# The first and last turns of a tokeniser's pipeline: other semaphores, a second pair of banks, another order, and a stage boundary that is folded into the next stage

## The chip, the cores and the metric

The kernel is one program on one core of a Trainium2 chip. TensorE (PE) multiplies matrices, VectorE (DVE), ScalarE (ACT) and GpSimd (POOL) work elementwise, SyncE (SP) issues transfers and waits for them; ACT issues transfers too. The engines run side by side and meet at semaphores. The metric is the device time of one launch in microseconds; lower is better. TensorE's clock has two levels, 1.2 and 2.4 GHz.

## What is computed

128 samples pass a convolutional tokeniser and then four more layers (an attention with L1 distances, a routed feed-forward net, a causal attention, a mixture of experts). The change touches the tokeniser and the passage from it to the first attention:

```python
def _L0_tok_ref(x, w1, b1, g1, be1, m1, v1, w2, ..., wq, bq, wk, bk, wv, bv, gamma, w3, b3, g3, be3, m3, v3):
    h = jnp.stack([x[:, :D // 2], x[:, D // 2:]], axis=1)
    h = _maxpool(jax.nn.relu(_bn(_conv1d(h, w1, b1, 1, 1), g1, be1, m1, v1)), 8)
    h = _maxpool(jax.nn.relu(_bn(_conv1d(h, w2, b2, 1, 1), g2, be2, m2, v2)), 4)
    h = _self_attn(h, wq, bq, wk, bk, wv, bv, gamma)
    return _bn(_conv1d(h, w3, b3, 2, 1), g3, be3, m3, v3)
...
h = _L0_tok_ref(x, ...)
h = h + _L0_attn_ref(_layernorm(h, axis=-1), ...)
```

`_bn` is a batch norm with given statistics; its scale g / sqrt(v + eps) is folded into the convolutions' weights at the start of the program.

## The kernel before

`tokenise` works on 16 groups of 8 samples in a software pipeline that is written out by hand. `run(eng, turn)` gives every engine the turns -3 to 17. In turn n TensorE does the first convolution of group c = n + 3 (four steps `first_conv(i)`, two matmuls each into banks 0 and 1, line L728), the second convolution of group f = n + 1 (`second_conv`, L735, banks 2 and 3), the self-attention of group n, the third convolution of m = n - 1 (L812), and the transposes of the layer norm of l = n - 2 (L827). VectorE takes the maximum of 8 out of each first convolution (`first_pool`, L582): `first_conv(i)` waits until both maxima of the step before have left the banks, `pe.wait_ge(pool1[r], c * CH + i)`. Turns -3 and -2 hold nothing but such steps.

When the maxima of a group are complete, ScalarE makes `h1` of them (L663). SyncE then stores `h1` in `tok_bounce` (L387, `keep`), loads the input of the group after next (L374, `load`), waits for the store, and loads it back six times, shifted, as `taps` of the second convolution (L395, `stack`). Groups 0 and 1 of the input are loaded by ScalarE's queue.

At the start SyncE issues 16 small loads on the semaphore `folds` (L381: the norm columns `cols`, `ident`, then the pieces of `w1` and `w2`), eight on `weights` (L383), and 17 of later layers (L399), all on the queue that later carries `tok_bounce` and the inputs. VectorE waits for all 16 `folds`, makes the norms (L458 to L467), and folds them into `w1` and `w2` (L469, L471); then it waits for `weights` and does four further folds (L473 to L477), of which the first two filling turns need none.

In turn 15 TensorE ends with the transposes of group 13 (L827) and those of the next layer's `l1.wq` (L835); turn 16 begins with the transposes of the last softmax (L756), from which the last group's third convolution follows (`probT` on ScalarE, L767, `h3` on VectorE L606, L812).

The last step is `xT` (L701, L702), which SyncE stores in `x_dram` and `half_dram` (L404 to L406, `store`). Then it loads the first pair of samples for the next stage (`fetch_x`, L265 to L267) and waits until every store has landed (L433). `p.end()` (L58 to L62) opens a block of its own in which SyncE clears each semaphore of the stage, between two barriers of all engines. The next stage, `l1_and_routed`, multiplies queries (L1318), adds their bias, and then begins its 64 pairs of samples with tiles on VectorE (L1241) and ScalarE (L1285), which it writes into the same `arena` that holds `xT`.

## Time and profile before

| | us |
|---|---|
| median of three runs | 5706.46 |
| the runs | 5703.04, 5706.46, 5713.29 |
| profiled execution, its own time | 5707.84 |
| its span (first to last instruction) | 5706.1 |

| engine | busy us (share of the span) |
|---|---|
| TensorE | 5382.8 (94%) |
| VectorE | 5140.5 (90%) |
| ScalarE | 5058.2 (89%) |
| GpSimd | 414.4 (7%) |

The tokeniser takes the first 345 us of the span. Shares over the whole span say little about it: read its stretches.

### The profile page before, as it was taken

The numbers are of one execution on the slowest core, as the hardware profiler recorded it, in microseconds if no ns is written. First come the engines' busy times: TensorE is split into PE (matmuls) and PEld (weight loads), VectorE is DVE, ScalarE is ACT, GpSimd is POOL, SyncE is SP. The second block draws the span as 40 slices with busy tenths as digits, with TensorE's granted clock in tenths as the row PEclk, the third lists the DMA queues.
The fourth block names the chain that finished last, engine by engine and source line by source line (L and its number), as shares of the span: only waits on it lengthen the run. The fifth ranks groups of instructions, "written<-read, shape, count | busy, mean of one in ns | idle before, by whom it ended". The sixth has DMA issues, their size and how long they took to land. (4 is left out here: it accounts for less than half of the span.)

```text
span 5706.1 us, 133684 instructions
## 1 busy us (share of the span) xinstructions
PE 5382.8 (94%) x50178; PEld 2212.1 (39%) x50198; DVE 5140.5 (90%) x8868; ACT 5058.2 (89%) x7262; POOL 414.4 (7%) x301
## 2 busy tenths in 40 slices
PE   7979999999999999999999999999999879989878
PEld 3433333333333333333333333333333556666533
DVE  5879999999999999999999999999999758888686
ACT  2579999999999999999999999999999659999844
POOL 1100000000000000000000000000000223333320
PEclk9989999999999999999999999999999989999989
DMA  8912222222222222222222222222222200000000
GB/s 144 153 44 77 69 69 69 65 77 68 69 69 68 75 68 68 69 70 76 68 66 69 76 70 68 67 68 76 69 69 69 69 1 1 0 0 0 1 12 19
DMA packets 402342, 342.67 MB, mean 60 GB/s; under 512 B 64723, under 2 KB 373971, under 8 KB 383955
## 3 DMA queue, kind: packets, MB, share of 16 engines
q1 hardware_dynamic: 401362, 332.86, 23.1%
q8 instruction: 410, 6.72, 0.5%
q10 hardware_dynamic: 384, 1.57, 0.2%
q14 instruction: 186, 1.52, 0.1%
HBM read 181.14 MB, written 153.11 MB: 59 GB/s over the span
## 5 line engine op out<-in xcount | busy, mean ns | idle before, releaser
L1285 ACT ACTIVATE arena<-l_qs,l1w_nxh 128x1024 f32<-128x1024 f32 x3712 | 3899.9, 1145 | 98.0 <-PE banks L1305 94.6
L1305 PE MATMUL banks<-arena,l1w_window 128*32 128x512 f32 x32768 | 3600.1, 594 | 61.2 <-DVE arena L1241 33.2
L1241 DVE TENSOR_SCALAR arena<-l_qs,l1w_xT 128x1024 f32<-128x1024 f32 x4480 | 3088.3, 748 | 84.2 <-PE banks L1305 83.9
L1305 PEld LDWEIGHTS banks<-arena,l1w_window 128*32 128x32 f32 x32768 | 1022.9, 110 | 2493.2 <-issue 2189.1
L1576 ACT ACTIVATE ca_pr<-ca_sc,ca_nmax 128x128 f32<-128x128 f32 x1024 | 396.0, 397 | 14.1 <-DVE ca_nmax L1547 14.1
L119 POOL TENSOR_TENSOR rt_ln_rstd<-rt_ln_var,rt_ln_minus_half 128x8 f32<-128x8 f32 x16 | 26.5, 1654 | 4213.6 <-DVE rt_ln_var L109 4213.6
L1498 POOL TENSOR_TENSOR ca_pr<-ca_pr,ca_tot 128x1024 f32<-128x1024 f32 x128 | 242.9, 1898 | 471.2 <-DVE ca_tot L1525 471.2
L1539 DVE TENSOR_TENSOR ca_sc<-banks,arena 128x1024 f32<-128x1024 f32 x128 | 156.8, 1225 | 104.7 <-PE banks L1633 104.7
L1149 DVE SCALAR_TENSOR_TENSOR banks<-banks,l_xterm,l_terms 128x128 f32<-128x128 f32 x768 | 223.6, 355 | 0.0
L1167 DVE TENSOR_TENSOR l1w_a<-l1w_a,l_den 128x512 f32<-128x512 f32 x256 | 176.2, 688 | 44.8 <-issue 44.8
L1576 ACT ACTIVATION_READ_ACCUMULATOR ca_pr<-ca_sc,ca_nmax 128x1 f32 x1024 | 202.2, 198 | 0.0
L1173 DVE STREAM_TRANSPOSE l_aT<-l1w_a 128x512 f32<-128x512 f32 x256 | 181.1, 708 | 0.1
L1156 DVE TENSOR_REDUCE l_den<-l1w_a 128x4 f32<-128x516 f32 x256 | 175.4, 685 | 3.5 <-ACT l1w_a L1260 3.5
L1260 ACT ACTIVATE l1w_a<-banks 128x512 f32<-128x512 f32 x256 | 150.6, 588 | 18.2 <-DVE banks L1149 18.2
L1588 ACT ACTIVATE ca_prT<-banks 128x1024 f32<-128x1024 f32 x128 | 130.7, 1021 | 38.7 <-PE banks L1701 37.0
L1547 DVE TENSOR_REDUCE ca_nmax<-ca_sc 128x8 f32<-128x1024 f32 x128 | 155.2, 1212 | 1.2
L1140 DVE TENSOR_TENSOR l_v<-banks,l1w_bv 128x1024 f32<-128x1024 f32 x128 | 152.5, 1191 | 0.0
L1633 PE MATMUL banks<-ca_k,ca_q 64*128 64x128 f32 x2048 | 150.2, 287 | 0.9 <-issue 0.9
L1649 PE MATMUL banks<-ca_xT,arena 64*128 64x256 f32 x1024 | 138.4, 390 | 7.0 <-DVE ca_k L1543 3.6
L1683 PE MATMUL banks<-ca_prT,ca_v 128*64 128x128 f32 x2048 | 138.5, 277 | 4.8 <-ACT ca_outT L1594 4.7
L1701 PE MATMUL banks<-arena,ca_pr 128*128 128x128 f32 x1024 | 140.7, 280 | 0.0
L1694 PE MATMUL banks<-arena,ca_xT 64*128 64x512 f32 x256 | 73.2, 649 | 71.2 <-ACT ca_k L1603 36.6
(269 smaller groups left out, 4419.7 us busy)
## 6 DMA issues: line engine op xcount, KB each, us to landing
l_bounce<-l1w_a SPq DMA_DIRECT2D x1024, 64.0 KB, 2.1
l_eT<-l_bounce SPq DMA_DIRECT2D x256, 256.0 KB, 3.2
l_by_query<-l_aT SPq DMA_DIRECT2D x1024, 64.0 KB, 2.5
l_aS<-l_by_query SPq DMA_DIRECT2D x64, 1024.0 KB, 4.9
arena<-tok_bounce SPq DMA_DIRECT2D x96, 128.0 KB, 7.3
l1w_xT<-l_x SPq DMA_DIRECT2D x128, 64.0 KB, 4.0
arena<-in_x_rows_dram SPq DMA_DIRECT2D x56, 128.0 KB, 4.8
tok_bounce<-tok_h SPq DMA_DIRECT2D x16, 257.0 KB, 3.9
```

Source lines behind the costliest of these rows:

```text
L1140: nc.vector.tensor_tensor(v[:, b, :], PS[:, 4 + 2 * b:6 + 2 * b, :].rearrange("p a c -> p (a c)"), bv[:], ALU.add).then_inc(s.v, 1)
L1149: nc.vector.scalar_tensor_tensor(out=logits, in0=logits, scalar=xterm[:, bank, c:c + 1], in1=terms[:, c // 2], op0=ALU.subtract, op1=ALU.add)\
L1156: nc.vector.tensor_reduce(den[:, slot, :], a[:, slot, :, 0:T + 1], AX.X, ALU.add).then_inc(s.total, 1)
L1167: nc.vector.tensor_tensor(e, e, spread(den[:, slot, :], 2, T), ALU.mult).then_inc(s.norm, 1)
L1173: nc.vector.transpose(aT[:, slot].rearrange("p a (c k) -> p c a k", c=QUADS), a[:, slot, :, 0:T].rearrange("p c (a r) -> p c a r", r=32)). ...
L1241: nc.vector.tensor_scalar(tiles[:, m, c, :], qs[:, j, :], xT[:, j, 0, key:key + 1], 0.0, ALU.subtract, ALU.max).then_inc(s.tile_vector, 1)
L1285: nc.scalar.activation(tiles[:, m, c, :], qs[:, j, :], ACT.Abs, scale=0.5, bias=nxh[:, j, key:key + 1]).then_inc(s.tile_scalar, 1)
L1305: mm = nc.tensor.matmul(PS[32 * c:32 * c + 32, bank % 2, :], window[:, hh, BANK_QUADS - 1 - kq:BANK_QUADS - 1 - kq + 32], tiles[:, m, :, h ...
L1498: nc.gpsimd.tensor_tensor(pr[:, b], pr[:, b], spread(tot[:, e], 2, TOK), ALU.mult).then_inc(s.norm, 1)
L1539: nc.vector.tensor_tensor(sc[:, e], PS[:, 2:4, :].rearrange("p a (h t) -> p (a h) t", t=TOK), spread(mask[:], 1, HEADS), ALU.add).then_inc ...
L1547: nc.vector.tensor_reduce(nmax[:, e], sc[:, e], AX.X, ALU.max, negate=True).then_inc(s.nmax, 1)
L1576: last = nc.scalar.activation(pr[:, (b + 1) % CG, c, :], sc[:, e, c, :], ACT.Exp, bias=nmax[:, e, c:c + 1], accum_out=tot[:, e, c:c + 1])
```

## The change

1. `cols` and `ident` have a semaphore of their own, `norm_cols`; the norms wait for these two alone. The other 14 loads stay on `folds`, every second of them on ScalarE's queue, ahead of the input's 12. The fold of `w1` waits for them.
2. The four further folds (`later_folds`) stand behind VectorE's turn -3.
3. In turns -3 and -2 (`filling`) the first convolution's steps go in turn to banks 0, 1 and 4, 5, and a step waits for the maxima of the step before the last.
4. The transposes that stood at the end of turn 15 (`x_transposes`, `query_transposes`), and the copies of them (`x_copies`), stand in turn 16, behind the last softmax's transposes and `probT`.
5. `fetch_x` stands ahead of the last five stores; SyncE waits for no store at the end. `stored` is waited for in the next stage: by VectorE and ScalarE ahead of their first tiles, by SyncE behind pair 0.
6. `p.end()` of the tokeniser is gone; its semaphores are cleared with those of the next stage, at that stage's end.

```diff
-        s = p.sems(LN_SEMS + "folds weights veps root scale rows folded shift0 shift merged edges_a edges_b warm "
+        s = p.sems(LN_SEMS + "norm_cols folds weights veps root scale rows folded shift0 shift merged edges_a edges_b warm "
...
+        def filling(n):
+
+            return isinstance(n, int) and n < -1
+
+        def conv1_bank(n, i):
+
+            return 4 * (i % 2) if filling(n) else 0
+
+        def not_last(n):
+
+            return not isinstance(n, int) or n != GROUPS - 1
...
-                for dst, src in loads[:first]:
+                for dst, src in loads[:2]:
+                    sp.dma_start(dst, src).then_inc(s.norm_cols, 16)
+                for dst, src in loads[2:first:2]:
                     sp.dma_start(dst, src).then_inc(s.folds, 16)
...
+                sp.wait_ge(stored[0], 48)
+                fetch_x(sp, x_dram, half_dram, l1, 0, 0)
                 for n in range(GROUPS - BEHIND, GROUPS):
                     sp.wait_ge(s.xT, n + 1)
                     store(n, n % 2)
-                sp.wait_ge(stored[0], 48)
-                fetch_x(sp, x_dram, half_dram, l1, 0, 0)
-                for j in range(2):
-                    sp.wait_ge(stored[j], 24 * GROUPS)
...
-                dve.wait_ge(s.folds, 16 * first)
+                dve.wait_ge(s.norm_cols, 32)
...
+                dve.wait_ge(s.folds, 16 * (first - 2))
...
-                dve.wait_ge(s.weights, 16 * (len(loads) - first))
-                nc.vector.tensor_tensor(wk[:], wk2[:, 0, 0:D], wk2[:, 1, 0:D], ALU.add).then_inc(s.merged, 1)
-                nc.vector.tensor_tensor(bk[:], bqk[:, 1:2], bqk[:, 2:3], ALU.add).then_inc(s.merged, 1)
-                nc.vector.tensor_tensor(gbv[:], gamma[:], bv[:], ALU.mult).then_inc(s.merged, 1)
-                w3v = w3[:].rearrange("p b t c -> p (b t) c")
-                nc.vector.tensor_tensor(w3v, w3v, spread(PS[:, 2, 0:P], 1, 8), ALU.mult).then_inc(s.folded, 1)
-                dve.wait_ge(s.merged, 3)
+                def later_folds():
+                    dve.wait_ge(s.weights, 16 * (len(loads) - first))
+                    nc.vector.tensor_tensor(wk[:], wk2[:, 0, 0:D], wk2[:, 1, 0:D], ALU.add).then_inc(s.merged, 1)
+                    nc.vector.tensor_tensor(bk[:], bqk[:, 1:2], bqk[:, 2:3], ALU.add).then_inc(s.merged, 1)
+                    nc.vector.tensor_tensor(gbv[:], gamma[:], bv[:], ALU.mult).then_inc(s.merged, 1)
+                    w3v = w3[:].rearrange("p b t c -> p (b t) c")
+                    nc.vector.tensor_tensor(w3v, w3v, spread(PS[:, 2, 0:P], 1, 8), ALU.mult).then_inc(s.folded, 1)
+                    dve.wait_ge(s.merged, 3)
...
+                    if isinstance(n, int) and n == -3:
+                        later_folds()
...
+                for dst, src in loads[3:first:2]:
+                    nc.scalar.dma_start(dst, src).then_inc(s.folds, 16)
...
+                    if there(n - 1) and not there(n):
+                        x_copies(n - 3, 1 - j, (n + 2) // 2)
...
-                pe.wait_ge(s.folds, 16 * first)
+                pe.wait_ge(s.norm_cols, 32)
...
-                            pe.wait_ge(pool1[r], c * CH + i)
+                            pe.wait_ge(pool1[r], count(c * CH + i - (1 if filling(n) else 0)))
                         for r in range(2):
-                            nc.tensor.matmul(PS[:, r, :], w1[live[r], :], xin[live[r], 1 - j, i * 512:(i + 1) * 512],
+                            nc.tensor.matmul(PS[:, conv1_bank(n, i) + r, :], w1[live[r], :], xin[live[r], 1 - j, i * 512:(i + 1) * 512],
...
+                        x_transposes(n - 1)
+                        query_transposes()
...
-        p.end()
+        l1.mine.extend(p.mine)
...
+                for j in range(2):
+                    sp.wait_ge(given.stored[j], 24 * GROUPS)
+                for j in range(2):
+                    dve.wait_ge(given.stored[j], 24 * GROUPS)
+                for j in range(2):
+                    act.wait_ge(given.stored[j], 24 * GROUPS)
```

SyncE at the tokeniser's end. Before, the last store, the fetch, the end of the block with the wait for both `stored`, and the block of 57 clears (L62; ISA is a clear):

```order
L404 DMA l_x<-arena 128x4x128 [waits tok_xT]
L405 DMA l_x<-arena 64x4x128
L406 DMA l_half<-arena 128x4x128
L265 DMA l1w_xT<-l_x 128x128 [waits tok_stored0]
L266 DMA l1w_xT<-l_x 128x128
L267 DMA l1w_nxh<-l_half 128x128
L377 UNCONDITIONAL_BRANCH [waits tok_stored1,tok_stored0]
L59 UNCONDITIONAL_BRANCH [waits barrier_Pool_Activation_PE_DVE_SP_release]
L62 ISA x57
L58 UNCONDITIONAL_BRANCH
L1059 UNCONDITIONAL_BRANCH [waits barrier_Pool_Activation_PE_DVE_SP_release]
L265 DMA l1w_xT<-l_x 128x128 [waits l1_v_psum]
```

After, from the same store:

```order
L420 DMA l_x<-arena 128x4x128 [waits tok_xT]
L421 DMA l_x<-arena 64x4x128
L422 DMA l_half<-arena 128x4x128
L391 UNCONDITIONAL_BRANCH
L1092 UNCONDITIONAL_BRANCH [waits barrier_Pool_Activation_PE_DVE_SP_release]
L267 DMA l1w_xT<-l_x 128x128 [waits l1_v_psum]
L268 DMA l1w_xT<-l_x 128x128
L269 DMA l1w_nxh<-l_half 128x128
```

The fetch now stands 15 rows further up, ahead of the five last stores; the clears are gone from here. At the next stage's end SyncE has, before, then after:

```order
L1058 UNCONDITIONAL_BRANCH
L59 UNCONDITIONAL_BRANCH [waits barrier_Pool_Activation_PE_DVE_SP_release]
L62 ISA x69
L58 UNCONDITIONAL_BRANCH
L59 UNCONDITIONAL_BRANCH [waits barrier_Pool_Activation_PE_DVE_SP_release]
```

```order
L1091 UNCONDITIONAL_BRANCH
L60 UNCONDITIONAL_BRANCH [waits barrier_Pool_Activation_PE_DVE_SP_release]
L63 ISA x127
L59 UNCONDITIONAL_BRANCH
L60 UNCONDITIONAL_BRANCH [waits barrier_Pool_Activation_PE_DVE_SP_release]
```

58 clears more stand there: the tokeniser's 57 and the new `norm_cols`.

TensorE behind the third convolution of turn 15, before:

```order
L812 MATMUL banks<-tok_h,tok_w 128x256 x7
L827 MATMUL banks<-tok_ident,tok_ln_xn 128x128 [waits tok_done,tok_ln_done]
L827 MATMUL banks<-tok_ident,tok_ln_xn 128x128 x3
L835 MATMUL banks<-l1w_ident,l1w_wq 128x128 [waits tok_pool1_1,tok_pool1_0,l1w_folded]
L835 MATMUL banks<-l1w_ident,l1w_wq 128x128 x7
L756 MATMUL banks<-tok_ident,tok_prob 128x128 [waits tok_norm]
L756 MATMUL banks<-tok_ident,tok_prob 128x128 x7
L767 MATMUL banks<-tok_probT,tok_vT 64x128 [waits tok_done,tok_v,tok_probT]
L767 MATMUL banks<-tok_probT,tok_vT 64x128 x7
```

After (L770 is `x_transposes`, L779 `query_transposes`, L799 the softmax's transposes, L813 the product with the values):

```order
L858 MATMUL banks<-tok_h,tok_w 128x256 x7
L799 MATMUL banks<-tok_ident,tok_prob 128x128 [waits tok_norm]
L799 MATMUL banks<-tok_ident,tok_prob 128x128 x7
L770 MATMUL banks<-tok_ident,tok_ln_xn 128x128 [waits tok_done,tok_ln_done]
L770 MATMUL banks<-tok_ident,tok_ln_xn 128x128 x3
L779 MATMUL banks<-l1w_ident,l1w_wq 128x128 [waits tok_pool1_1,tok_pool1_0,l1w_folded]
L779 MATMUL banks<-l1w_ident,l1w_wq 128x128 x7
L813 MATMUL banks<-tok_probT,tok_vT 64x128 [waits tok_done,tok_v,tok_probT]
L813 MATMUL banks<-tok_probT,tok_vT 64x128 x7
```

The softmax's eight transposes moved ahead of twelve others, which now stand between them and the product.

## Rows read from the trace of the kernel before

**Rows 1.** The page's group list, its costliest group: busy us, mean ns | idle before.
```profile
L1285 ACT ACTIVATE arena<-l_qs,l1w_nxh 128x1024 f32<-128x1024 f32 x3712 | 3899.9, 1145 | 98.0 <-PE banks L1305 94.6
```

**Rows 2.** Busy time of each engine by stretch; last: granted clock, DMA share, GB/s.
```profile
15.00:28.50 13.50, 6.86 (x18) 2.93 (x18) 5.75 (x16) 0.00 (x0) 2.28 (x5) 1.00 1.05 375
...
28.50:35.00 6.50, 3.62 (x10) 1.07 (x8) 2.58 (x4) 0.43 (x1) 4.70 (x3) 1.00 0.06 15
...
150.00:250.00 100.00, 92.09 (x686) 49.99 (x684) 87.07 (x138) 54.94 (x164) 11.46 (x7) 1.00 0.99 155
```

**Rows 3.** Timeline of the start, compute: start us, us, what, idle before and releaser.
```profile
16.25 0.17 DVE L458 TENSOR_SCALAR tok_veps<-tok_cols 128x3 f32<-128x3 f32 x1 [15.00 <-DMA tok_w<-in_c_w_dram]
...
20.29 2.08 PE L728 MATMUL banks<-arena,tok_w 48*128 48x512 f32 x4 [0.89 <-DVE tok_w L471]
...
20.66 1.22 DVE L477 TENSOR_TENSOR tok_w<-tok_w,banks 128x1024 f32<-128x1024 f32 x1
...
25.97 1.29 DVE L582 TENSOR_REDUCE tok_h1raw<-banks 128x64 f32<-128x512 f32 x2 [2.23 <-PE banks L728]
...
34.57 0.72 ACT L663 ACTIVATE tok_h<-tok_h1raw,tok_shift 128x512 f32<-128x512 f32 x1 [26.07 <-DVE tok_h1raw L582]
...
48.49 2.08 PE L728 MATMUL banks<-arena,tok_w 48*128 48x512 f32 x4 [1.44 <-DVE tok_h1raw L582]
```

**Rows 4.** Timeline of the start, DMA issues and the first wait on the last of them.
```profile
1.29 5.69 ACTq L374 DMA_DIRECT2D arena<-in_x_rows_dram  x12
...
1.71 6.94 SPq L381 DMA_DIRECT2D tok_w<-in_c_w_dram  x14
...
21.59 0.34 SPq L399 DMA_DIRECT2D rtw_ids<-in_route_id_dram  x1
...
30.23 0.72 POOL L209 TENSOR_TENSOR rtw_ws<-rtw_ws,rtw_ident 128x256 f32<-128x256 f32 x1 [11.38 <-DMA rtw_ids<-in_route_id_dram]
...
35.70 2.75 SPq L374 DMA_DIRECT2D arena<-in_x_rows_dram  x6
...
39.39 2.67 SPq L395 DMA_DIRECT2D arena<-tok_bounce  x6
```

**Rows 5.** Time to landing: L374 issued 1 to 7 us, L374 issued 38 to 39.
```profile
DMA to landing us min/median/max: 3.4/6.6/8.9
...
DMA to landing us min/median/max: 5.9/5.9/5.9
```

**Rows 6.** Timeline of the end of turn 15 and of turn 16.
```profile
316.34 1.23 DVE L629 TENSOR_TENSOR tok_prob<-tok_prob,tok_total 128x1024 f32<-128x1024 f32 x1
...
318.23 1.11 PE L827 MATMUL banks<-tok_ident,tok_ln_xn 128*128 128x128 f32 x4 [4.03 <-DVE tok_ln_xn L114]
...
320.84 1.91 PE L756 MATMUL banks<-tok_ident,tok_prob 128*128 128x128 f32 x8
...
323.87 1.09 PE L767 MATMUL banks<-tok_probT,tok_vT 128*64 128x128 f32 x16 [1.11 <-ACT tok_probT L656]
```

**Rows 7.** Timeline of the boundary behind tokenise.
```profile
338.77 0.62 SPq L406 DMA_DIRECT2D l_half<-arena  x1
...
345.67 1.98 PE L1318 MATMUL banks<-l1w_xT,l1w_wq 64*64 64x128 f32 x32 [9.11 <-PEq L58]
...
349.03 23.18 ACT L1285 ACTIVATE arena<-l_qs,l1w_nxh 128x1024 f32<-128x1024 f32 x22 [3.35 <-DVE l_qs L1117]
```

**Rows 8.** SP's own waits from 300 to 350 us: in total, times, longest.
```profile
SPq L433 <- DMA l_half<-arena: 0.6, 1, 0.6
```

**Rows 9.** Timeline of the two later stage boundaries.
```profile
4629.43 0.69 DVE L920 TENSOR_TENSOR h<-h,arena 128x512 f32<-128x512 f32 x1
...
4634.44 0.10 POOL L1490 MEMSET ca_ln_minus_half<- 128x4 f32 x1 [18.25 <-SPq L1487]
...
5414.73 0.42 DVE L1554 TENSOR_TENSOR h<-h,banks 128x256 f32<-128x256 f32 x1
...
5418.02 1.28 ACT L1924 ACT_TABLE_LOAD   x1 [8.63 <-PEq L58]
```

More of the change, by code:

```diff
@@ L48, in sem @@
     def sem(self, name):
[L49 removed]
+        s = self.sem_ctx.enter_context(self.nc.semaphore(f"{self.name}_{name}"))
         self.mine.append(s)
@@ L257, in l1_weights @@
     x_in = [p.sem(f"x_in{j}") for j in range(2)]
-    return named(wq=wq, wv=wv, bv=bv, fan=fan, fan_b=fan_b, ident=ident, wk_rows=wk_rows,
+    stored = [p.sem(f"stored{j}") for j in range(2)]
+    return named(ctx=ctx, stored=stored, wq=wq, wv=wv, bv=bv, fan=fan, fan_b=fan_b, ident=ident, wk_rows=wk_rows,
                  wk_cols=wk_cols, bq=bq, loads=loads, loaded=loaded, window=window, wall=wall, qsum=qsum, qsum_b=qsum_b,
@@ L283, in tokenise @@
     with ExitStack() as ctx:
-        p = Part(nc, ctx, "tok")
+        p = Part(nc, ctx, "tok", l1.ctx)
         w1 = p.sb("w1", [P, P])
@@ L696, in turn @@
                         last.then_inc(s.done, 1)
[L697 to L702 removed]
+                    if there(l) and not_last(n):
+                        x_copies(l, j, loaded)
                 run(act, turn)
@@ L737, in second_conv, with x_transposes, query_transposes @@
                             mm.then_inc(conv2[o], 1)
+                    def x_transposes(n):
+                        pe.wait_ge(s.ln_done, n - 1)
+                        if there(n - 1):
+                            pe.wait_ge(s.done, n)
+                        for g in range(GP):
+                            mm = nc.tensor.transpose(PS[:, 4, g * TOK:(g + 1) * TOK],
+                                                     ln.xn[:, 2 * g:2 * g + 2, :].rearrange("p b w -> p (b w)"), ident[:])
+                        mm.then_inc(s.x_psum, 1)
+                    def query_transposes():
+                        pe.wait_ge(given.folded, FOLDS)
+                        for r in range(2):
+                            pe.wait_ge(pool1[r], GROUPS * CH)
+                        for hh in range(HEADS):
+                            mm = nc.tensor.transpose(PS[:, hh // 4, (hh % 4) * P:(hh % 4 + 1) * P], l1.wq[:, hh, :], l1.ident[:])
+                        mm.then_inc(given.wqT_psum, 1)
                     def energy(a):
@@ L758, in turn @@
                         mm.then_inc(s.pT, 1)
+                    if there(n - 1) and not there(n):
+                        x_transposes(n - 1)
+                        query_transposes()
                     if there(c):
@@ L821, in turn @@
                         second_conv(1)
-                    if there(l):
-                        pe.wait_ge(s.ln_done, l + 1)
-                        if there(m):
-                            pe.wait_ge(s.done, n)
-                        for g in range(GP):
-                            mm = nc.tensor.transpose(PS[:, 4, g * TOK:(g + 1) * TOK],
-                                                     ln.xn[:, 2 * g:2 * g + 2, :].rearrange("p b w -> p (b w)"), ident[:])
-                        mm.then_inc(s.x_psum, 1)
-                    if isinstance(n, int) and n == 15:
-                        pe.wait_ge(given.folded, FOLDS)
-                        for r in range(2):
-                            pe.wait_ge(pool1[r], GROUPS * CH)
-                        for hh in range(HEADS):
-                            mm = nc.tensor.transpose(PS[:, hh // 4, (hh % 4) * P:(hh % 4 + 1) * P], l1.wq[:, hh, :], l1.ident[:])
-                        mm.then_inc(given.wqT_psum, 1)
+                    if there(l) and not_last(n):
+                        x_transposes(n)
                     if isinstance(n, int) and n == 16:
```

23 lines of the change are left out of this document (12 added, 11 removed).

## The prediction

> **What bounds the kernel now.** I read the list of groups first: the costliest group is ScalarE's tiles of the first attention, 3899.9 us with 98.0 us of idle time in front of all of them [rows 1]. Nothing of the change touches that stage's inner work, so the kernel gets shorter only by what the stage's first tile starts earlier, less what is added behind its last one. The question is therefore the path through the tokeniser's 345 us. The table of stretches splits it in three. From 150 to 250 us TensorE is busy for 92.09 of 100 us and VectorE for 87.07 [rows 2]: the middle turns are full, and the change leaves them alone. The start is not: from 15 to 28.5 us VectorE works for 5.75 us of 13.5 [rows 2]. The timeline of the start shows why. VectorE's norms begin at 16.25 and waited 15.00 us for the last piece of `tok_w`; the first convolution runs at 20.29. From there to 48.49 stand eight identical steps, each 2.08 us of matmuls and 1.29 us of maxima one behind the other: (48.49 - 20.29) / 8 = 3.53 us a step [rows 3]. At the other end stands the boundary, where TensorE stands still for 9.11 us [rows 7].
>
> **Part 1: norms and small loads.** The norms leave the path, since `cols` and `ident` are the first two loads of the queue. What is left is the weights' pieces and the input. SP's 14 loads took 6.94 us to issue, 0.50 each; ScalarE's 12 took 5.69, 0.47 each [rows 4]. The last piece was issued at 8.2 and released VectorE at 16.25 [rows 3]: 8.1 us. With half of them on each queue the last is issued at 4.7, and with the same 8.1 us it is there at 12.8 at the latest. The input pays: seven issues stand ahead of it, 7 x 0.50 = 3.5 us. Its first load landed 3.4 us after 1.29, at 4.7, its last 8.9 us after 6.5, at 15.4 [rows 4, 5]: 0.97 us from one to the next, the sixth at 9.6. Moved by 3.5 us the sixth, which completes group 0, lands at 13.1. First convolution at 13.1 instead of 20.29, so -7.2 us here. From both sides: if the pieces meet less traffic and the input loses nothing, 10; if the input's transfers now share with SP's big weights from the start, 15.
>
> **Part 2: two bank pairs.** A step no longer waits for its predecessor's maxima; 1.29 us of maxima fit beside 2.08 us of matmuls, so a step costs 2.08 us. `h1` of group 0 began 34.57 - 20.29 = 14.28 us after the first step; now 14.28 - 3 x (3.53 - 2.08) = 9.9 us after it, at 23.0 instead of 34.57. `later_folds` costs VectorE 1.22 us for the big one [rows 3] and about as much as 0.2 us for each of three tiny ones, 1.9 us by estimate. VectorE has 0.8 us to spare in each step, so some 0.5 us of it shows; TensorE is ready for turn -1 at 13.1 + 7 x 2.08 + 3.53 + 0.5 = 31.7. It waits for `weights`; before they had landed by 20.66, and VectorE arrives there only at 22.7.
>
> **What is late next.** Turn -1 needs the input of group 2, and SyncE issues it behind `keep`, which waits for `h1`. Before, these transfers met empty queues: the DMA share is 1.05 until 28.5 us and 0.06 from there to 35 [rows 2], `h1` came at 34.57, `tok_bounce` had landed at 39.39, and the last of group 2's loads, issued at 38.0, landed 5.9 us later at 43.9 [rows 3 to 5], 4.6 us ahead of its use. Now `h1` comes at 23.0, in the middle of the weights' transfers. The row on the last of these tells what such a queue costs: a load of 64 numbers, issued at 21.59, released POOL at 30.23, 8.6 us [rows 4]. The weights' bytes do not change, and the input's start 3.5 us later while the small pieces fill most of that gap, so I let the engines come free at 29.2, 0.7 us later than before. `tok_bounce` then lands some 3.5 us behind that, at 32.7 (before, 3.7 us behind the first issue of L374), and group 2's input 4.5 us behind it, at 37.2. So turn -1 begins at 37.2, not 31.7: 48.49 - 37.2 = **-11.3 us** for parts 1 and 2 together, and every later turn moves by the same, for the inputs of group 3 are wanted a whole turn later.
>
> The Trainium skill, "DMA: Bandwidth & Descriptors", section "Queues, rings and completion order", says that an engine consumes a ring's descriptors in order and takes turns only between rings; by it `tok_bounce` stands behind all of SP's weights, and the sum is the one above. The row of 8.6 us agrees. Without such an order (the first rival) it would be 5 us more. The same page, section "Issuing engines are not separate DMA queues", says that issuing from two engines saves only the sequencer's time. By it the ACT half of the loads gives the pieces 3.5 us and takes as much from the input; the landing rows before can't contradict it.
>
> **Part 3: the order in turns 15 and 16.** The last softmax was ready at 316.34 + 1.23 = 317.57, and its transposes ran at 320.84, behind two groups of others; the product with the values began at 323.87 [rows 6]. Now the transposes come first, 1.91 us, then 1.11 us of L827's kind and eight more for `wq`, taken as 1.91 again, for those still stand ahead of the product: 317.6 + 4.9 = 322.5, **-1.35 us**. `probT` on ScalarE is ready before that. If the transposes for `wq` overlap more, -2; if TensorE is at its lower level longer, 0.
>
> **Part 4: the boundary.** SP's last store was issued by 338.77 + 0.62 = 339.39; then it issued the fetch, waited 0.6 us for the stores, and the next stage's first matmuls ran at 345.67, its first ScalarE tile at 349.03 [rows 7, 8]. The two later boundaries price the clears: 4634.44 - 4630.12 = 4.32 us with 69 clears, 5418.02 - 5415.15 = 2.87 us with 43 [rows 9], so 0.056 us a clear and 0.47 us for the rest. With no clears and the fetch landed long ago, the matmuls start at 339.39 + 0.47 + 0.2 = 340.1: -5.6 us. VectorE and ScalarE then wait for the stores; these had landed when SP's wait ended, by the same prices at 345.67 - 0.2 - 0.47 - 57 x 0.056 = 341.8, and the first tile is due at 340.1 + 3.36 = 343.4, so the wait is covered by 1.6 us; without that cover it costs what it lasts. The clears aren't saved, they are moved: 58 x 0.056 = +3.2 us at the next stage's end, where all engines wait as here. Net **-2.4 us**.
>
> **The sum.** -11.3 - 1.35 - 2.4 = -15.05 us, against the profiled execution's own 5707.84: 5692.8. The median of the runs shown is 1.4 us lower, which gives 5691.4. I say **5692**.
>
> **The rivals.** The edge between no change and a gain is 0.2%, 11.4 us, about what a measurement of this kernel can tell: 5695.0.
>
> - *No queue in front.* The weights are through earlier, or `tok_bounce` passes them. Group 2's input is there 43.9 - 34.57 = 9.3 us after `h1`, at 32.3; turn -1 then begins 16.2 us earlier than before, in all -20: 5688. For it speaks that TensorE would be ready at 31.7; against it the 8.6 us of the tiny load. 0.20.
> - *The input pays more.* With SP's weights beside it from 5 us on, the sixth load lands at 15 and the engines come free at 32. Turn -1 begins at 40.0 (32 + 3.5 + 4.5), -8.5, in all -12: 5696. For it speaks the share of 1.05, so that any byte moved forward pushes another back. 0.18.
> - *The transfers bound the middle.* Their share from 150 to 250 us is 0.99 [rows 2]. If they and not the engines set a turn's length, an earlier start of the engines is given back there, and only parts 3 and 4 stay: 5704. Against it stand TensorE's 92 us of 100. 0.07.
> - *Slower.* `later_folds` waits on VectorE for `weights`, and all maxima are queued behind it; before, the same wait delayed nothing but itself. It is free while the weights land before 31.7 - 22.7 behind the cover of group 2's input, that is by about 28; each us later costs one. At 43 the gain is gone, at 55 the kernel is 0.2% slower, 5718. The rows have everything landed by 30.23. 0.03.
> - The clock or something else unnamed makes the filling turns no shorter: 5699 to 5705. 0.02.
>
> **How the numbers follow.** The forecast has 0.50 and by itself 5688 to 5696 (first step between 10 and 15, engines free between 28 and 30.5, part 3 between 0 and -2). The range is 5686 to 5699: it takes in the two rivals beside it and leaves out 0.12. Faster by over 0.2%: 0.44 of the forecast's 0.50, the first rival's 0.20, 0.07 of the second's 0.18, together 0.71. Slower 0.03. The rest, 0.26, is within 0.2%.
>
> **What would show it.** In the timeline of the changed kernel: the norms at about 5 us; the first convolution at 13 and eight steps of about 2 us, with an idle TensorE between the eighth and turn -1; `tok_bounce` landing over 8 us after its issue instead of under 4; the following turns as long as before; the product with the values some 5 us behind the softmax; no gap of 5 us at the boundary, but one of 7.5 us at the end of the next stage. I am wrong if turn -1 begins at 32 or at 40, if the middle turns get longer, or if the first tile waits for the stores.

## The result, and the profile after

| | before | after |
|---|---|---|
| median, 18 runs each, us | 5714.24 | 5700.18 |
| the runs | 5703.04 to 5719.55 | 5694.89 to 5707.59 |
| profiled execution, its own time | 5707.84 | 5701.0 |
| its span | 5706.1 | 5699.3 |

The ratio is 0.9976 with a 95% interval of 0.9970 to 0.9982: faster by 14.1 us, and by more than the 0.2% that I had set as the edge. My forecast was 5692 (-15.05 us) with a range of 5686 to 5699, and 5700.18 lies outside it. Two things are in that miss. The kernel before has a median of 5714.24 in these 18 runs, where three runs had given 5706.46, so a difference that was forecast almost as measured landed 8 us too low. And the difference itself is right only as a sum: two of its terms were wrong by 3.2 and 1.7 us with opposite signs, which is luck. One execution of the kernel before, among those beside the part kernels below, took 22459 us at a mean granted clock of 0.66 and is left out of every figure here.

The two profiled executions differ by 6.8 us only, less than half of the medians' difference. How much of a trace is this run's and how much the kernel's is therefore part of the question, and for it I took further profiles of both kernels.

The costliest group, as on the page of the kernel before [rows 1], is unchanged work:

```profile
L1324 ACT ACTIVATE arena<-l_qs,l1w_nxh 128x1024 f32<-128x1024 f32 x3712 | 3901.5, 1144 | 94.8 <-PE banks L1344 91.4
```

The timeline of the start, to be read against [rows 3] and [rows 4] (start, duration, engine, line, what, idle before and its releaser):

```profile
0.80 3.65 ACTq L662 DMA_DIRECT2D tok_w<-in_c_w_dram  x7
...
3.37 0.17 DVE L472 TENSOR_SCALAR tok_veps<-tok_cols 128x3 f32<-128x3 f32 x1 [2.12 <-DMA tok_ident<-in_ident_dram]
...
4.49 6.77 ACTq L388 DMA_DIRECT2D arena<-in_x_rows_dram  x12
...
15.26 10.81 PE L754 MATMUL banks<-arena,tok_w 48*128 48x512 f32 x24 [8.74 <-issue]
...
24.10 0.73 ACT L691 ACTIVATE tok_h<-tok_h1raw,tok_shift 128x512 f32<-128x512 f32 x1 [11.32 <-DVE tok_h1raw L598]
...
24.83 0.44 SPq L415 DMA_DIRECT2D rtw_ids<-in_route_id_dram  x1
...
25.32 0.34 SPq L403 DMA_DIRECT2D tok_bounce<-tok_h  x1
...
33.90 0.72 POOL L210 TENSOR_TENSOR rtw_ws<-rtw_ws,rtw_ident 128x256 f32<-128x256 f32 x1 [27.93 <-DMA rtw_ids<-in_route_id_dram]
...
35.51 2.67 SPq L411 DMA_DIRECT2D arena<-tok_bounce  x6
...
40.50 2.08 PE L754 MATMUL banks<-arena,tok_w 48*128 48x512 f32 x4 [9.99 <-DMA arena<-in_x_rows_dram]
```

The norms are off the path: 3.37 in place of 16.25. The first convolution is at 15.26 in place of 20.29, and the eight steps are through 15 us later in place of 28: `h1` stands at 24.10 where it stood at 34.57. The store of it is issued at 25.32 and has landed at 35.51, 10.2 us later. From 30.51 on TensorE stands still for 9.99 us, and what ends the wait is group 2's input (L388, issued from 25.70 on, behind the store). Turn -1 begins at 40.50 where it began at 48.49.

The stretches, with TensorE's busy time first and last the granted clock, the transfer engines' share and GB/s; the middle of the tokeniser is as it was [rows 2]:

```profile
1.00:4.00 3.00, 0.00 (x0) 0.00 (x0) 0.32 (x4) 0.00 (x0) 1.18 (x3) 1.00 0.23 52
4.00:7.00 3.00, 1.62 (x6) 1.36 (x6) 0.65 (x4) 0.00 (x0) 1.97 (x5) 1.00 0.60 112
...
28.50:35.00 6.50, 2.01 (x6) 0.37 (x2) 2.58 (x4) 0.00 (x0) 1.04 (x2) 1.00 1.12 347
150.00:250.00 100.00, 92.12 (x684) 49.41 (x676) 87.36 (x139) 57.70 (x180) 9.82 (x6) 1.00 0.99 155
```

The end of the tokeniser, against [rows 6] and [rows 7]:

```profile
311.31 1.23 DVE L645 TENSOR_TENSOR tok_prob<-tok_prob,tok_total 128x1024 f32<-128x1024 f32 x1
312.59 1.09 PE L799 MATMUL banks<-tok_ident,tok_prob 128*128 128x128 f32 x8 [3.44 <-DVE tok_prob L645]
...
313.52 0.60 PE L770 MATMUL banks<-tok_ident,tok_ln_xn 128*128 128x128 f32 x4
313.72 1.02 ACT L682 ACTIVATE tok_probT<-banks 128x1024 f32<-128x1024 f32 x1 [1.95 <-PE banks L799]
...
313.96 1.04 PE L779 MATMUL banks<-l1w_ident,l1w_wq 128*128 128x128 f32 x8
...
314.92 1.09 PE L813 MATMUL banks<-tok_probT,tok_vT 128*64 128x128 f32 x16
...
329.83 0.62 SPq L422 DMA_DIRECT2D l_half<-arena  x1
...
331.04 1.99 PE L1357 MATMUL banks<-l1w_xT,l1w_wq 64*64 64x128 f32 x32 [3.42 <-PEq L391]
...
334.50 3.23 ACT L1324 ACTIVATE arena<-l_qs,l1w_nxh 128x1024 f32<-128x1024 f32 x3 [3.43 <-DVE l_qs L1152]
```

And the end of the first attention, against [rows 9]:

```profile
4616.85 0.69 DVE L953 TENSOR_TENSOR h<-h,arena 128x512 f32<-128x512 f32 x1
4625.47 0.10 POOL L1529 MEMSET ca_ln_minus_half<- 128x4 f32 x1 [21.86 <-SPq L1526]
```

The lead over the kernel before is 8.0 us at turn -1, 4.3 at the softmax's maximum of turn 1, 5.0 at that of turn 15, 8.9 at the product with the values, 14.5 at the first tile, 12.6 at the first attention's last addition (4616.85 against 4629.43), and 9.0 behind the gap that follows it, 7.93 us in place of 4.32.

### The profile page after: what moved, and what is told of

It is laid out like the page before. It is cut to its first block and busy times, and to the rows that moved or that the text cites. A ratio compares the mean times of both kernels' runs of the same rounds, so it can differ in the third digit from the quotient of the medians.

```text
span 5699.3 us, 133696 instructions
## 1 busy us (share of the span) xinstructions
PE 5389.4 (95%) x50198; PEld 2215.0 (39%) x50198; DVE 5139.8 (90%) x8868; ACT 5061.5 (89%) x7262; POOL 414.4 (7%) x301
```

## Experiments

Ratios are to the kernel before, measured beside each, with 95% intervals; 0.001 is 5.7 us. Since one profile can't tell a few us of drift from an effect, each experiment is read at its own place of the trace.

**The parts alone.** Three kernels carry one part each; the rest is the code of before. The edit of `e_boundary` is the change's items 5 and 6, that of `e_end` the moved transposes, that of `e_start` everything else.

> Only the start of the change (edits 1 to 3: norm semaphore and split small loads, later folds, two bank pairs); the last turns and the boundary are as before. Queue theory: turn -1 waits for group 2's input behind the weights, so its first convolution stands at 40.5 us as in the changed kernel (-8.0), and some of it is lost again in turns 0 and 1 because TensorE's granted level rises later: -4 to -8 us of the time before. Rival, the start brings nothing lasting and the measured -14 us come from the boundary and the end: -1 to +1 us.

> Only edit 4: the order of the last turns (transposes of the last softmax first). My prediction priced it at -1.35 us, the two profiles at -3.9. If the -3.9 is the order itself, the kernel is 3 to 4 us faster than before; if it came of TensorE's clock level, which was high there in one profile and low in the other, it is 1 to 1.5 us faster, and the softmax's transposes take 1.9 us as before.

> Only edits 5 and 6: the fetch ahead of the last stores, no wait for the stores, clears moved behind the first attention. Theory: -5.6 us up to the first tile, +3.2 to +3.6 us at that stage's end for 58 more clears, -2 us in all. Rival, the first tiles wait for the stores and the boundary gives less than 3 us: then 0 or slower by 1.

| | ratio | what its place in the trace shows |
|---|---|---|
| start alone | 0.9981 (0.9972 to 0.9990) | turn -1 at 40.77 |
| end alone | 0.9995 (0.9985 to 1.0004) | last softmax's maximum to product: 8.05 us, before 11.96 |
| boundary alone | 0.9995 (0.9986 to 1.0004) | last transposes to first tile 7.99 us, before 13.58; gap behind the attention 7.96 |

That is -10.9, -2.9 and -2.9 us, the last two with intervals that reach over nothing (-8.6 to +2.3). The sum, -16.7, is within them of the -14.1 of all together. The start carries the change; it gave more than the -4 to -8 us that I expected of it. In `e_end` the softmax's transposes ran at the higher level as in the changed kernel, so it did not by itself tell order from clock; part 3 below comes back to it.

**The same kernels again.** No edit.

> The kernel before once more, for a second profile. Three profiles with its first turns stand by now, and the second softmax's maximum (turn 1) stood at 90.6, 94.3 and 91.8 us in them. If the moment at which TensorE's granted level rises varies from run to run, it stands anywhere from 90 to 95; the first convolution at 20 to 21.4, turn -1 at 48 to 49.

> The changed kernel once more, for a second profile. Its first profile and that of the start alone (same first turns) put turn 1's maximum at 86.3 and 79.5 us, though turn -1 began at 40.5 and 40.8 in both. Theory, the moment at which TensorE's level rises is the run's and not the change's: turn -1 again at 40 to 41, turn 1's maximum anywhere from 79 to 87. Rival, the change itself delays the rise: within 1 us of 86.3.

> The kernel before, a third profile. From turn -1's first convolution to the maximum in turn 1 the four profiles with these first turns took 42.1, 42.2, 46.0 and 46.1 us. Theory, it is the run that decides at which step TensorE's level rises: 42 or 46 again.

> The changed kernel, a third profile. The same stretch took 45.8, 45.8, 46.4 and 38.8 us in the profiles with these first turns. Theory, the run decides: 38.8, 42 or 46. Rival, the change has moved the rise for good by one step: 45.8 again.

> The kernel before, a fourth profile, for the same question: 42 or 46 us from turn -1 to turn 1's maximum, and a first attention of 4278 to 4284 us from its first tile to its last addition.

Their single times were 5719.28, 5708.45 and 5711.10 us (before) and 5697.94 and 5705.07 us (after). Together with the part kernels, by the place that each shares with one of the two (us):

| | with the parts of before | with the parts of after |
|---|---|---|
| turn -1's first convolution | 48.49, 49.81, 47.40, 48.97, 48.17, 49.60 | 40.50, 40.22, 40.44, 40.77, 41.03 |
| from there to turn 1's maximum | 42.1, 46.0, 38.7, 45.9, 46.1, 42.2 | 45.8, 45.8, 46.4, 38.8, 46.4 |
| last softmax's maximum to product | 11.96, 11.95, 11.96, 11.95, 11.07, 10.83 | 8.04, 8.04, 9.17, 8.05, 9.07, 9.32 |
| last transposes to first tile | 13.58, 13.55, 13.54, 13.54, 13.51, 13.51 | 8.00, 8.00, 8.03, 7.99, 7.99 |
| gap behind the first attention | 4.32, 4.32, 4.32, 4.32, 4.44, 4.90 | 7.93, 7.93, 7.93, 7.96, 7.93 |

In each row the profiles are the four of before, then the part kernels; or the three of after, then the others. In both part kernels of the last row's first column the two semaphores `stored` are cleared there as well; that fits the 4.44 of `e_end`, and leaves some 0.5 us of the 4.90 of the start-alone kernel unexplained. The means differ by -8.15, +1.1, -3.0, -5.5 and, without the 4.90, +3.6 us.

The second row answers the open question. In the first pair of profiles 3.7 us of the lead were gone between turn -1 and turn 1. TensorE's level rose later there: turn 0's convolution took 1.13 us in the profile of before, and in that of after its products of 128 columns still took 1.22 for four and the next convolution 2.08. But four profiles of the kernel before alone show 38.7, 42 and 46 us (the 38.7 lay outside what I expected of `before_3`), and with the parts of after the shortest and the longest stand side by side. So the run moves the moment at which the level rises. Whether the change moves it as well, five or six profiles on each side can't tell: the means differ by 1.1 us, single runs by up to 7. The same spread is seen for the first attention, from its first tile to its last addition: 4280.4, 4280.7, 4282.1, 4276.6 us in the profiles of before, 4282.4, 4281.4, 4282.5 in those of after, and 4274 to 4284 in all.

**Where the transfers wait.** Three kernels vary what stands ahead of group 0's store.

> The changed kernel with all 14 pieces of w1 and w2 on SyncE's queue, so that ScalarE's queue issues the input from 1.3 us on as before. My theory of the missing 3.3 us at turn -1: the transfer engines stand half idle until 7 us in the changed kernel (shares of 0.23 and 0.60), and all that is queued, the store of h1 and group 2's input last, is late by that. Then, although the first convolution comes later here than in the changed kernel (17 in place of 15, since the pieces share the engines with the input), turn -1 begins at 36.5 to 38 in place of 40.2 to 41.0, and the time is 2 to 4 us below that of the changed kernel. Rival, turn -1 hangs on the first convolution: it begins at 42 and the time is 2 us above it.

> The changed kernel without the second pair of banks. Queue theory: h1 of group 0 comes at 29 in place of 24, its store lands at 35 to 36 all the same, and turn -1 is then bound by the steps: 15.2 + 8 x 3.53 = 43.5 us. So the pairs are worth 3 us at turn -1 and not the 11.6 us that they take off the steps. Rival, the store is late by as much as h1: turn -1 at 45 or more.

> The changed kernel, with the 17 loads of the later layers' weights (4 MB) issued behind group 1's and group 2's stacks in place of ahead of group 0's store. Queue theory: the store of h1 and group 2's input then meet a queue that is nearly empty; the store lands some 4 us after its issue in place of 10.2, and turn -1's first convolution stands at 32 to 34 us, 6 to 8 us earlier than in the changed kernel; the time is 4 to 8 us below it. First rival, the store and the input take as long anyway (their own small pieces bound them, not the weights): turn -1 at 39 to 41 and no difference. Second rival, the weights collide with later inputs, whose share of the engines is 0.9 and more there: turn 1 or 2 is late by the same amount, and the time is the same or up to 6 us longer.

`e_noact` puts the pieces back on one queue, `e_nobank` takes the second pair away, `e_defer` moves the later layers' weights:

```diff
 # e_noact
-                for dst, src in loads[2:first:2]:
+                for dst, src in loads[2:first]:
                     sp.dma_start(dst, src).then_inc(s.folds, 16)
...
-                for dst, src in loads[3:first:2]:
-                    nc.scalar.dma_start(dst, src).then_inc(s.folds, 16)
 # e_nobank
-            return isinstance(n, int) and n < -1
+            return False
 # e_defer
-                for weights in (l1, routed):
-                    for dst, src in weights.loads:
-                        sp.dma_start(dst, src).then_inc(weights.loaded, 16)
...
                     group(n, n % 2, True, n >= BEHIND)
+                    if n in (1, 2):
+                        weights_of((routed, l1)[n - 1])
```

`e_noact`, its first convolution, the store, the release of POOL by the last of the weights, the store's landing (which is when L411 is issued) and turn -1; then two of its stretches:

```profile
18.55 10.84 PE L752 MATMUL banks<-arena,tok_w 48*128 48x512 f32 x24 [10.22 <-DVE tok_w L486]
...
28.17 0.34 SPq L403 DMA_DIRECT2D tok_bounce<-tok_h  x1
...
31.92 0.73 POOL L210 TENSOR_TENSOR rtw_ws<-rtw_ws,rtw_ident 128x256 f32<-128x256 f32 x1 [24.15 <-DMA rtw_ids<-in_route_id_dram]
...
33.75 2.67 SPq L411 DMA_DIRECT2D arena<-tok_bounce  x6
...
38.08 2.08 PE L752 MATMUL banks<-arena,tok_w 48*128 48x512 f32 x4 [4.25 <-DMA arena<-in_x_rows_dram]
```

```profile
1.00:4.00 3.00, 0.00 (x0) 0.00 (x0) 0.14 (x3) 0.00 (x0) 0.86 (x2) 1.00 0.66 124
4.00:7.00 3.00, 0.30 (x1) 0.33 (x2) 0.67 (x5) 0.00 (x0) 1.50 (x5) 1.00 1.11 128
```

The first convolution is 3.3 us later than in the changed kernel, since it waits for VectorE's fold of the pieces (L486), and turn -1 is 2.4 us earlier. So turn -1 does not hang on the first convolution but on when the transfer engines are through. They are through later in the changed kernel, and there they started half idle: shares of 0.23 and 0.60 in the first two stretches, against 0.66 and 1.11 here. The time is 0.9969 (0.9958 to 0.9980), 17.7 us below before. The interval overlaps that of the whole change; at its place in the trace the gain stands clear, with 38.08 against 40.22 to 41.03 in the five profiles of the table. Half of edit 1, the part on ScalarE's queue, costs 2.4 us at turn -1.

`e_nobank`, which ran once, had turn -1 at 43.81, with no wait for a transfer but 1.44 us for VectorE, as each step:

```profile
30.55 0.34 SPq L403 DMA_DIRECT2D tok_bounce<-tok_h  x1
...
35.73 2.67 SPq L411 DMA_DIRECT2D arena<-tok_bounce  x6
...
43.81 2.08 PE L754 MATMUL banks<-arena,tok_w 48*128 48x512 f32 x4 [1.44 <-DVE tok_h1raw L598]
```

Its store was issued 5.2 us later and landed at the same moment, 35.73. So of the 8.15 us at turn -1 the pairs make 3.2 (43.81 - 40.59, the mean above) and the semaphore and the loads 4.9.

`e_defer` takes the 4 MB of later weights out of the way:

```profile
15.21 10.82 PE L757 MATMUL banks<-arena,tok_w 48*128 48x512 f32 x24 [8.58 <-issue]
...
24.81 0.33 SPq L403 DMA_DIRECT2D tok_bounce<-tok_h  x1
...
29.01 2.67 SPq L411 DMA_DIRECT2D arena<-tok_bounce  x6
...
33.74 2.08 PE L757 MATMUL banks<-arena,tok_w 48*128 48x512 f32 x4 [3.29 <-DMA arena<-in_x_rows_dram]
```

The store lands 4.2 us after its issue in place of 10.2, and turn -1 begins at 33.74. The ratio is 0.9965 (0.9951 to 0.9979), -20 us. TensorE waited for no transfer from 45 to 85 us, so the weights did not come into the way of later inputs. They came into VectorE's: GpSimd, which works on the routed weights as soon as they are there, now does so in turn 1, beside a softmax.

```profile
60.89 9.33 POOL L215 TENSOR_TENSOR rtw_wr<-rtw_wr,rtw_ws 128x2064 f32<-128x2064 f32 x2
62.72 3.44 DVE L648 TENSOR_TENSOR tok_prob<-tok_prob,tok_total 128x1024 f32<-128x1024 f32 x1
```

The product of VectorE took 3.44 us in place of 1.23 [rows 6], and TensorE waited 2.1 us for it: part of what the deferral gives goes there. The first convolution did not move (15.21): the later weights did not delay the input of group 0. It did not change what stands beside the input from 5.29 us on, SyncE's eight loads on `weights`. Of the rivals named before the run the first falls, the second too as it was put; its price is real but on another engine.

**Other suspects.**

> The changed kernel with 36 products of the identity with itself (128 columns, into bank 6, which nobody reads) on TensorE at the head of turn -1, in the 10 us in which it stands idle for group 2's input. If TensorE's level rises with work, turn -1's convolutions run at 1.1 us in place of 2.08, turn -1 and 0 get shorter by 4 to 8 us in all, and the time by as much. Rival, the level does not rise so early or the products outlast the wait: turn -1's convolutions take 2.08 us and the time is the same or up to 3 us longer.

> The changed kernel, with the tokeniser's 56 semaphores cleared by SyncE behind pair 0 of the next stage, while the other engines work, in place of at that stage's end. Theory: 56 clears at 0.056 to 0.062 us come off the gap at the end of the first attention, which goes from 7.9 us back to 4.5: -3.3 us. Rival, SyncE is late with pair 1's transfers by the 3.4 us and the stage waits for them: no difference.

```diff
 # e_warm, TensorE at the head of turn -1
+                    if isinstance(n, int) and n == -1:
+                        for _ in range(36):
+                            nc.tensor.matmul(PS[:, 6, 0:P], ident[:], ident[:], start=True, stop=True)
 # e_clears
-        l1.mine.extend(p.mine)
+        TOK_SEMS.extend(p.mine)
...
                 pair(0, 0)
                 for j in range(2):
                     sp.wait_ge(given.stored[j], 24 * GROUPS)
+                for done_with in TOK_SEMS:
+                    sp.sem_clear(done_with)
```

`e_warm`, TensorE's timeline, and its stretches (the last three numbers: granted clock, share, GB/s):

```profile
30.96 10.15 PE L807 MATMUL banks<-tok_ident 128*128 128x128 f32 x72
41.05 1.13 PE L754 MATMUL banks<-arena,tok_w 48*128 48x512 f32 x4
43.64 1.13 PE L754 MATMUL banks<-arena,tok_w 48*128 48x512 f32 x4 [1.47 <-DVE tok_h1raw L598]
47.67 2.08 PE L754 MATMUL banks<-arena,tok_w 48*128 48x512 f32 x4 [2.89 <-DMA arena<-tok_bounce]
```

```profile
41.00:45.00 4.00, 2.31 (x9) 0.63 (x8) 1.51 (x3) 0.00 (x0) 3.83 (x4) 1.00 1.11 136
45.00:50.00 5.00, 2.33 (x8) 0.81 (x12) 1.29 (x3) 0.00 (x0) 1.56 (x5) 0.51 1.11 189
50.00:72.00 22.00, 20.24 (x72) 7.14 (x64) 10.07 (x16) 5.68 (x21) 0.00 (x0) 0.50 0.88 124
```

Work did raise the level: turn -1's first two convolutions took 1.13 us. The third then stood before a second wait that had been hidden, group 0's stack at 47.67, issued at 35.98. After it the granted clock was 0.50, so 1.2 GHz, until 72 us, and turn 1's maximum came at 86.57, as in the changed kernel. The ratio, 0.9981 (0.9972 to 0.9990), is no better than that of the change, where I had expected 4 to 8 us. Filling TensorE's idle time gained nothing; behind one transfer stands the next.

`e_clears`, the gap:

```profile
4617.53 0.69 DVE L954 TENSOR_TENSOR h<-h,arena 128x512 f32<-128x512 f32 x1
4623.08 0.10 POOL L1532 MEMSET ca_ln_minus_half<- 128x4 f32 x1 [18.80 <-SPq L1529]
```

4.86 us in place of 7.93, so -3.07 for 56 clears, 0.055 each, and the stage took 4278.1 us, inside the 4274 to 4284 of the others. The time, 0.9976 (0.9964 to 0.9987), can't tell 3 us; the trace does.

**A version that beats both.** The two of `w1` stand ahead, the pieces of `w2` are folded with the later ones, the input has ScalarE's queue to itself; the weights are deferred and the clears are inside the first attention. `e_pairs` uses the second pair in turn -1 too (`n < 0` in `filling`), `e_all` has 14 products of the identity ahead of the first convolution as well.

> The version with the later layers' weights behind group 1's and 2's stacks and the clears inside the first attention; in addition the two pieces of w1 stand third and fourth in SyncE's queue with a semaphore of their own, the twelve of w2 behind them, their fold stands with the later folds behind turn -3, and ScalarE's queue carries the input alone. The first convolution then needs the sixth load of the input only, which landed at 9.6 us before: first convolution at 9.5 to 11 in place of 15.2, turn -1 at 28 to 30, 4 to 6 us earlier than with the weights deferred alone (33.7), the time 5680 to 5688. Rival, the pieces of w2 share the engines with the input, and it lands at 13 or later: turn -1 at 32 and no more than 2 us gained.

> The version with w1's pieces ahead, weights deferred and the clears inside the first attention, and the second pair of banks in turn -1 too; no products of the identity. If the pairs in turn -1 help, its third step, and with it turn 0, comes up to 3 us earlier than without them (turn 0's first convolution at 46.2 us there): 5678 to 5682. Rival, group 0's stack, whose transfers take until 36 to 37, bounds the third step: turn 0 at 45.5 to 46.2 and the time as without them.

> The same, with the second pair of banks in turn -1 too, and 14 products of the identity on TensorE while it waits for the input. A pair of banks lets turn -1's steps go at 2.1 to 2.6 us in place of 3.5: up to 4 us less, if group 0's stack has landed by the third step; the products may bring TensorE's level up before the filling turns, whose steps then go at VectorE's 1.35. Both together: 3 to 8 us below the version without them. Rival, the stack and group 3's input bound turns -1 and 0, and the level falls again: no difference.

```diff
-                for dst, src in loads[2:first:2]:
+                for dst, src in loads[2:4]:
+                    sp.dma_start(dst, src).then_inc(s.first_w, 16)
+                for dst, src in loads[4:first]:
                     sp.dma_start(dst, src).then_inc(s.folds, 16)
...
-                dve.wait_ge(s.folds, 16 * (first - 2))
+                dve.wait_ge(s.first_w, 32)
                 nc.vector.tensor_tensor(w1[:], w1[:], PS[:, 0, 0:P], ALU.mult).then_inc(s.folded, 1)
-                for r in range(2):
-                    nc.vector.tensor_tensor(w2[live[r]], w2[live[r]], PS[live[r], 1, 0:P], ALU.mult).then_inc(s.folded, 1)
                 def later_folds():
+                    dve.wait_ge(s.folds, 16 * (first - 4))
+                    for r in range(2):
+                        nc.vector.tensor_tensor(w2[live[r]], w2[live[r]], PS[live[r], 3, 0:P], ALU.mult).then_inc(s.folded, 1)
...
```

`e_w1first`:

```profile
11.13 10.81 PE L759 MATMUL banks<-arena,tok_w 48*128 48x512 f32 x24 [2.79 <-issue]
...
29.76 2.08 PE L759 MATMUL banks<-arena,tok_w 48*128 48x512 f32 x4 [2.77 <-DMA arena<-in_x_rows_dram]
```

`e_pairs`, its third step of turn -1:

```profile
34.93 2.08 PE L759 MATMUL banks<-arena,tok_w 48*128 48x512 f32 x4 [1.95 <-DMA arena<-tok_bounce]
```

| | ratio | turn -1 | turn 0 |
|---|---|---|---|
| `e_w1first` | 0.9955 (0.9941 to 0.9968) | 29.76 | 46.16 |
| `e_pairs` | 0.9954 (0.9941 to 0.9968) | 29.20 | 44.27 |
| `e_all` | 0.9954 (0.9940 to 0.9967) | 30.81 | 45.88 |

`e_w1first` has a median of 5682.83 us, 25.7 below before by the ratio, and is ahead of the change (its interval ends at 0.9968, that of the change begins at 0.9970). The pairs in turn -1 bring turn 0 1.9 us forward, of which 0.6 came with turn -1's own start; the times don't show it, and group 0's stack is what stops the third step. In `e_all` the products outlasted the wait (first convolution at 14.68), the first steps ran at the higher level, and the granted clock was 0.50 from 26 to 60 us. It gains nothing, where I had expected 3 to 8 us.

## Why the prediction came out as it did

**Parts 1 and 2, -11.3 us: mis-sized, measured -8.15.** The prediction says that it is wrong if turn -1 begins at 32 or at 40, and it begins at 40.5. The mechanism was the one named: the first step earlier, shorter steps, and then TensorE idle for group 2's input, whose store lands 10.2 us after its issue. The step that failed is "the input's start 3.5 us later while the small pieces fill most of that gap, so I let the engines come free at 29.2, 0.7 us later than before". The pieces fill little of it: in the changed kernel the share is 0.23 and 0.60 until 7 us, where the kernel before, with the pieces on one queue and the input on the other, has this:

```profile
1.00:4.00 3.00, 0.00 (x0) 0.00 (x0) 0.15 (x3) 0.00 (x0) 0.87 (x2) 1.00 0.67 129
4.00:7.00 3.00, 0.00 (x0) 0.00 (x0) 0.00 (x0) 0.00 (x0) 0.00 (x0) 1.00 1.12 146
```

That is (0.67 + 1.12 - 0.23 - 0.60) x 3 us = 2.9 us of all engines, and as they are full from there on, it comes back at the end: the last of the weights releases POOL 3.7 us later than before (33.90, 30.23) where I had allowed 0.7, the store has landed at 35.51 for 32.7, and turn -1 is at 40.5 for 37.2. `e_noact` shows that most of it is the split's: with one queue for the pieces POOL is released at 31.92 and turn -1 begins 2.4 us earlier. That the split costs it by the idle engines is read from the shares. The release at 31.92 still lies 1.5 us behind the mean of the profiles with the old start (29.19 to 31.57), and that part stays open.

The first convolution, which waits for the input's sixth load, was at 15.26 for 13.1, just behind the upper bound that I had named. The second rival, "the input pays more", had turn -1 at 40.0, and I gave it 0.18: at this place it was the better forecast. Its cause, SyncE's weights beside the input from 5 us on, is not settled. `e_defer` takes away the 4 MB issued from 10.18 us on, and the first convolution stands where it stood; but the eight loads on `weights`, issued from 5.29, stayed in every kernel with the split.

The Trainium skill, "DMA: Bandwidth & Descriptors", section "Queues, rings and completion order", says that on each DMA engine descriptors are consumed in the order of their ring. The landings agree: the store issued at 25.32 and the one issued at 30.55 without the pairs both landed at 35.5 to 35.7, behind the same weights, and 4.2 us after issue without them. The same page's section "Issuing engines are not separate DMA queues" says that transfers issued by several engines run on the same 16 DMA engines and that only the time of issuing is saved. `e_noact` agrees that the split gained nothing, and shows that it cost: undone, it gives 2.4 us at turn -1.

**The steps** are faster than 2.08 us. The first four maxima stand 1.7 to 1.8 us apart, and 24 matmul rows took 10.81 us, 1.80 for four. It changed nothing, since the transfer bounds.

**Every later turn moves by the same**: true on the mean from turn 1's to turn 15's maximum (222.0 and 221.9 us). From turn -1 to turn 1 the means differ by 1.1 us, and in a single pair of profiles the level's rise adds 0, 3.5 or 7.5 us.

**Part 3, -1.35 us: mis-sized, measured -3.0.** The step that failed is that all twenty transposes run at the lower level and one group behind the other, 1.91, 1.11 and 1.91 us, "for those still stand ahead of the product". In the changed kernel's profile the softmax's eight took 1.09 us and the twelve others 0.60 and 1.04, most of it beside ScalarE's copy of `probT` (313.72 for 1.02 us), which the product waits for anyway; it follows at 314.92. My bounds of 0 to -2 took no account of that copy. But the twelve fit beside it only at the higher level. In `after_3` the copy ended at 317.56 and the product stood behind the transposes:

```profile
316.53 1.03 ACT L682 ACTIVATE tok_probT<-banks 128x1024 f32<-128x1024 f32 x1 [1.95 <-PE banks L799]
...
318.86 1.58 PE L813 MATMUL banks<-tok_probT,tok_vT 128*64 128x128 f32 x16
```

`e_nobank` is the one profile with the new order in which the softmax's eight transposes ran at the lower level:

```profile
315.79 1.97 PE L799 MATMUL banks<-tok_ident,tok_prob 128*128 128x128 f32 x8 [3.42 <-DVE tok_prob L645]
...
320.25 1.51 PE L813 MATMUL banks<-tok_probT,tok_vT 128*64 128x128 f32 x16
```

There 10.2 us pass from the maximum (310.09) to the product, 1.8 less than the 11.96 of before: at the lower level the order alone comes near to what I forecast. The other 1 to 2 us hang on the level. With the old order these eight took 1.91 us in all six profiles, with the new one 1.09 to 1.13 in eleven of twelve. From the maximum to the product it is 8.04 us where the level stays up through all the transposes, and 8.9 to 9.3 where it falls behind the first eight. So the earlier place mostly met the higher level as well; no run shows why.

**Part 4, -5.6 + 3.2: measured -5.5 + 3.6.** The first tile waits for VectorE's `l_qs` and not for the stores. The later clears cost 3.61 / 58 = 0.062 us each, for the 0.056 taken from the other boundaries.

The parts sum to -8.15 - 3.0 - 5.5 + 3.6 = -13.05 us, or -12 with the 1.1 us between turn -1 and turn 1; the medians say -14.1, and the interval is 3.4 us to either side. Against the forecast's -15.05 the errors were +3.15, -1.65, +0.1 and +0.4, so half of the first was hidden by the second, and that the total came within 1 us is luck in that much. The absolute figure missed through the reference: the kernel before runs from 5703 to 5722 us, and three runs don't fix its median to within the 13 us that my range was wide. The range was built from the rivals' prices and had no term for that.

What stays open: which property of a run decides when TensorE's level rises and falls, and why the first attention takes 4274 to 4284 us with all but the same code.

## What to carry to other kernels

When a change lets an engine reach a store or a load earlier, price its wait by what is queued ahead, and then look at the whole line. Here the transfer engines were full from 7 us on, and microseconds in which they stood idle at their start came back at their end; so let the first bytes flow at once, and issue last what is needed last. Of a reordering, ask what the next consumer waits for besides: work that fits beside another engine's copy costs nothing, and whether it fits can hang on TensorE's level. Give a forecast as a difference, and let its range hold the spread of the reference.

## What the hardware showed unexpectedly

- The length of a stretch of unchanged code differs from run to run (38.7, 42 or 46 us from turn -1 to turn 1) with the moment at which TensorE's level rises; the column of the granted clock reads 1.00 while the matmuls take 2.08 us as at 1.2 GHz, and 0.50 only once the level had been up before (`e_warm`, `e_all`).
- Issuing can take longer than usual: the 12 input loads took 5.9 to 6.8 us to issue in the profiles with the split, for 5.7 before; there the 2 MB load L415 of `rtw_wr` took 3.3 to 3.8 us, but 0.61 before, in `e_noact`, and in `e_defer`, where it stands later. Full transfer engines alone are not the cause, as their share was just as high in `e_noact`. With the split the loads ahead of it, such as `l1w_wq`, landed 13 us after their issue, in `e_noact` 8.
- VectorE's product of two tensors of SBUF took 3.44 us in `e_defer`, 3.69 in `e_pairs`, 4.56 in `e_w1first` and 3.37 in `e_all` while GpSimd ran a long product of its own, 1.23 elsewhere. In both kernels of the change GpSimd's work lies in the filling turns, beside maxima that VectorE reads from PSUM, and these took 1.29 us. The Trainium skill, "SBUF — State Buffer", section "SBUF: two separate sides", describes a port pair that a VectorE operation with two SBUF inputs and GpSimd hold one at a time; the rows agree.
- A clear costs 0.055 to 0.062 us on SyncE when all engines wait for it. When SyncE does it beside the work, the gap loses that time (-3.07 us for 56 clears), and no cost shows in the stage, which varies by 10 us from run to run.
